# First projections placed between the transposes of the first batch's normalisation, with the x ring in other buffers

### What does this kernel compute?

```python
xn = _layernorm(x, axis=-1)                     # x: (16, 2048, 1024) f32
q, k, v = (split_heads(xn @ W + b) for W, b in ((Wq, bq), (Wk, bk), (Wv, bv)))   # 16 heads of 64
att = softmax(where(causal, q @ k.T / sqrt(64), -inf))
s = _layernorm(merge_heads(att @ v) @ Wo + bo) * gamma + beta
g = silu((silu(xn @ wg.T) * (xn @ wu.T)) @ wd.T)  # integer weights times 1/127, hidden 3072
return x + s * g
```

### What does the change do?

The first batch's transposes of tiles 6 to 15 each get one group of unit 0 (two pieces) behind them; the order of unit 0's groups goes by the tiles that they read, and its bounds come later. ScalarE and VectorE evacuate those groups within their normalisation loops. The first four weight preparations stand at earlier tiles. The x ring and the normalised tiles of the first batch lie in the buffers of the second set of K, Q and V. The new order of groups and bounds holds in both batches, the interleaving in the first alone.

```diff
--- before.py
+++ after.py
@@ -43,12 +43,18 @@
 HALF_POS = [0, 1, 1, 2, 3, 4, 5, 5, 6, 7, 8, 9, 10, 11, 11, 12, 13, 14, 15, 16, 17, 18, 19, 19]
 BOUND_BEFORE = {11: "mk", 17: "mq", 19: "tr", 21: "ng"}
 
+BOUND_BEFORE_0 = {25: "mk", 27: "mq", 29: "tr", 31: "ng"}
+GROUPS_0 = [("k", 0), ("q", 0), ("v", 0), ("v", 1), ("k", 1), ("q", 1), ("v", 2), ("v", 3),
+            ("k", 2), ("q", 2), ("v", 4), ("k", 3), ("q", 3), ("v", 5), ("v", 6), ("v", 7)]
+
+BETWEEN = 10
+
 
 def slot_groups(u):
+    if u == 0:
+        return GROUPS_0
     g = [("k", tc) for tc in range(4)] + [("q", tc) for tc in range(4)]
-    if u == 0:
-        g += [("v", j) for j in range(8)]
-    elif u < 7:
+    if u < 7:
         g += [("v", j) for j in (range(4) if u % 2 else range(4, 8))]
     return g
 
@@ -68,8 +74,9 @@
         for h in range(max(24, 2 * len(groups))):
             d = 0 if u == 0 else HALF_POS[h]
             gi = h // 2
-            if h in BOUND_BEFORE:
-                key = (u, BOUND_BEFORE[h], 0)
+            bound = BOUND_BEFORE if u else BOUND_BEFORE_0
+            if h in bound:
+                key = (u, bound[h], 0)
                 bank[key] = (gi + 1) % 2
                 before[key] = held[bank[key]]
                 number[key] = n
@@ -118,7 +125,7 @@
             PREP.append(_w)
 NPREP = len(PREP)
 
-PREP_AFTER = {(0, "q", 1): 4, (0, "v", 1): 5}
+PREP_AFTER = {(0, "q", 3): 4, (0, "v", 5): 5}
 
 
 def old_weights(w):
@@ -310,8 +317,9 @@
     OH = [AR[:, 66560 + i * 1024:67072 + i * 1024] for i in range(2)]
     OL = [AR[:, 67072 + i * 1024:67584 + i * 1024] for i in range(2)]
 
-    XT = [f32(i * 2048, 1024) for i in range(4)]
-    XN = [f32(57344 + i * 2048, 1024) for i in range(2)]
+
+    XT = [[f32(at + i * 2048, 1024) for i in range(4)] for at in (36864, 0)]
+    XN = [[f32(at + i * 2048, 1024) for i in range(2)] for at in (20480, 57344)]
 
 
 
@@ -410,15 +418,15 @@
                 n = b * 16 + tt
                 if tt > 3:
                     sp.wait_ge(a_xn, n - 3)
-                sp.dma_start(out=XT[n % 4][:, :], in_=x_rows(x_in, b, tt)).then_inc(ld_x[n % 4], 16)
+                sp.dma_start(out=XT[b][n % 4][:, :], in_=x_rows(x_in, b, tt)).then_inc(ld_x[n % 4], 16)
 
             for b in range(B_PER_CORE):
 
                 if b == 0:
                     for tt in range(16):
                         rows(b, tt)
-                        if tt in (2, 3, 9, 10):
-                            raw(b, (2, 3, 9, 10).index(tt))
+                        if tt in (1, 2, 6, 7):
+                            raw(b, (1, 2, 6, 7).index(tt))
                     for n in range(4, 6):
                         raw(b, n)
 
@@ -575,7 +583,7 @@
                         ins.then_inc(t_pj, 1)
                 elif kind in ("mk", "mq"):
 
-                    pe.wait_ge(a_sq, b * 64 + u * 8 + (4 if kind == "mk" else 8))
+                    pe.wait_ge(a_sq, b * 64 + u * 8 + (8 if kind == "mq" else 4 if u else 7))
                     for tc in range(4):
                         ins = pe.matmul(bank[tc * 32:(tc + 1) * 32, 0:512], blk_s[:, 0:32],
                                         (SQK if kind == "mk" else SQQ)[:, tc * 512:(tc + 1) * 512],
@@ -666,7 +674,7 @@
                     for j in range(4):
                         dc = q * 4 + j
                         ins = pe.transpose(bank[:, j * 128:(j + 1) * 128],
-                                           XN[tt % 2][:, dc * 128:(dc + 1) * 128], idf_s[:, :])
+                                           XN[b][tt % 2][:, dc * 128:(dc + 1) * 128], idf_s[:, :])
                     ins.then_inc(t_xt, 1)
 
             pe.wait_ge(ld_const, 80)
@@ -675,11 +683,14 @@
                 if b == 0:
                     for tt in range(16):
                         turned(b, tt)
+                        if tt > 5:
+                            for key, half in SLOT0[2 * tt - 12:2 * tt - 10]:
+                                piece(b, key, half)
                 else:
 
                     pe.wait_ge(a_sg, NBLK * 4)
 
-                for key, half in SLOT0:
+                for key, half in SLOT0[0 if b else 2 * BETWEEN:]:
                     piece(b, key, half)
                 pe.wait_ge(v_xlo, 32 * (b + 1))
                 for g in range(NPOS + 1):
@@ -813,12 +824,15 @@
                             act.wait_ge(t_o, b * NBLK * 4)
                         if tt > 2:
                             act.wait_ge(t_xt, b * 32 + (tt - 2) * 2)
-                        act.activation(XN[(tt - 1) % 2][:, :], XT[(n - 1) % 4][:, :], AF.Identity,
+                        act.activation(XN[b][(tt - 1) % 2][:, :], XT[b][(n - 1) % 4][:, :], AF.Identity,
                                        bias=nb_s[:, tt - 1:tt], scale=rs_s[:, tt - 1:tt]).then_inc(a_xn, 1)
                     if tt > 1:
                         xhi(b, tt - 2)
-                    if tt in (4, 6, 12, 14):
-                        prep(b, (4, 6, 12, 14).index(tt))
+                    at = (4, 6, 12, 14) if b else (3, 4, 6, 7)
+                    if tt in at:
+                        prep(b, at.index(tt))
+                    if b == 0 and tt > 8:
+                        evac(b, SLOT0_DONE[tt - 9])
 
             act.wait_ge(ld_const, 80)
             for b in range(B_PER_CORE):
@@ -827,7 +841,7 @@
                     act.wait_ge(v_eps, 1)
                     normalise(0)
 
-                for key in SLOT0_DONE:
+                for key in SLOT0_DONE[0 if b else BETWEEN - 1:]:
                     evac(b, key)
                     if key in PREP_AFTER:
                         prep(b, PREP_AFTER[key])
@@ -996,7 +1010,7 @@
                         ve.wait_ge(ld_x[n % 4], 16 * (n // 4 + 1))
                         for q in range(2):
                             ve.bn_stats(st_s[:, tt * 12 + q * 6:tt * 12 + q * 6 + 6],
-                                        XT[n % 4][:, q * 512:(q + 1) * 512]).then_inc(v_bn, 1)
+                                        XT[b][n % 4][:, q * 512:(q + 1) * 512]).then_inc(v_bn, 1)
                         ve.wait_ge(v_bn, n * 2 + 2)
                         ve.bn_aggr(mv_s[:, tt * 2:tt * 2 + 2], st_s[:, tt * 12:tt * 12 + 12]).then_inc(v_ag, 1)
                     if tt > 2:
@@ -1006,8 +1020,11 @@
                         ve.wait_ge(a_rs, n + 1)
                         ve.scalar_tensor_tensor(nb_s[:, tt:tt + 1], mv_s[:, tt * 2:tt * 2 + 1], -1.0,
                                                 rs_s[:, tt:tt + 1], AL.mult, AL.mult).then_inc(v_nb, 1)
-                    if tt in (5, 7, 13, 15):
-                        prep(b, (5, 7, 13, 15).index(tt))
+                    at = (5, 7, 13, 15) if b else (4, 5, 7, 8)
+                    if tt in at:
+                        prep(b, at.index(tt))
+                    if b == 0 and tt > 8:
+                        low(b, SLOT0_DONE[tt - 9])
 
             ve.memset(eps_s[:, :], 1e-5).then_inc(v_eps, 1)
             ve.wait_ge(ld_const, 80)
@@ -1016,7 +1033,7 @@
                 if b == 0:
                     normalise(0)
 
-                for key in SLOT0_DONE:
+                for key in SLOT0_DONE[0 if b else BETWEEN:]:
                     if key[1] in ("k", "q", "v"):
                         low(b, key)
                     else:
```

### What does the profiler show before the change?

The page is one execution under the profiler, slowest core; times in us unless marked ns, Lnnn a source line. Parts: engine busy times, 40 slices in busy tenths (PEclk is TensorE's granted clock), DMA queues, the critical chain, the costliest instruction groups (busy, mean ns, idle before and its releaser), DMA issues.

```text
span 4632.5 us, 88595 instructions; the slowest of 8 cores (4614.5 to 4632.5 us)
## 1 busy us (share of the span) xinstructions
PE 4399.3 (95%) x33728; PEld 2676.9 (58%) x33728; DVE 2093.6 (45%) x3337; ACT 1489.9 (32%) x2460; POOL 23.9 (1%) x52
## 2 busy tenths in 40 slices
PE   7999999986999999999999999999879999999998
PEld 4544444433776667766754444444346776667765
DVE  5576666676312222222346676666752312222222
ACT  5344444455211111111244444444551111111111
POOL 0000000000000000000000000000000000000000
PEclk9999999999999999999999999999999999999999
DMA  3222222113554454534521010100034453444542
GB/s 107 47 53 60 51 50 43 31 36 84 171 172 127 133 169 153 174 121 143 181 90 31 24 35 26 31 26 17 19 110 164 160 178 128 132 169 153 177 132 99
DMA packets 188736, 464.20 MB, mean 100 GB/s; under 512 B 22690, under 2 KB 55716, under 8 KB 187556
## 3 DMA queue, kind: packets, MB, share of 16 engines
q1 hardware_dynamic: 186788, 439.67, 29.6%
q0 software_dynamic: 1536, 18.88, 2.6%
HBM read 427.00 MB, written 52.43 MB: 103 GB/s over the span
## 4 chain that ended last, share of the span: by engine, by line
PE 82%; issue 5%; DVE 5%; ACT 4%; DMA 3%; SPq 1%; DVEq 0%; ACTq 0%
PE ps_sc L713 26%; PE ps_j L559 13%; PE ps_sc L727 7%; PE ps_j L746 7%; PE ps_o L641 6%; PE ps_j L570 6%; PE ps_sc L614 6%; PE ps_s L746 3%; PE ps_o L746 3%; PE ps_s L651 2%; ACT arena_r L859 2%; DVE arena_r L1063 2%; DMA arena_r<-scr_gu 2%; DVE arena_r L962 0%; ACT arena_r L869 0%
## 5 line engine op out<-in xcount | busy, mean ns | idle before, releaser
L713 PE MATMUL ps_sc<-arena_x,arena_r 128*128 128x256 bf16 x12288 | 1357.3, 274 | 38.8 <-DVE arena_r L1115 17.6
L713 PEld LDWEIGHTS ps_sc<-arena_x,arena_r 128*128 128x128 bf16 x12288 | 1205.8, 98 | 190.8 <-issue 44.3
L859 ACT ACTIVATE arena_r<-ps_sc,negm_s 128x1024 f32<-128x1024 f32 (+2 forms) x640 | 599.9, 983 | 906.9 <-PE ps_sc L614 849.4
L1115 DVE SCALAR_TENSOR_TENSOR arena_r<-ps_sc,arena_r 128x256 f32<-128x256 f32 x384 | 162.9, 425 | 1470.6 <-PE ps_sc L713 942.2
L559 PE MATMUL ps_j<-arena_x,arena_r 128*128 128x512 bf16 x3072 | 697.8, 381 | 19.9 <-DVE arena_r L962 16.1
L1063 DVE TENSOR_TENSOR arena_r<-arena_r 128x1024 bf16<-128x1024 f32 (+2 forms) x640 | 653.3, 1059 | 5.6 <-ACT arena_r L869 0.4
L1057 DVE CAST arena_r<-arena_r 128x1024 bf16<-128x1024 f32 (+2 forms) x616 | 375.7, 611 | 457.6 <-ACT arena_r L859 419.7
L559 PEld LDWEIGHTS ps_j<-arena_x,arena_r 128*128 128x128 bf16 x3072 | 286.1, 98 | 398.8 <-issue 77.1
L641 PE MATMUL ps_o<-arena_r 128*64 128x512 bf16 (+3 forms) x3840 | 421.2, 355 | 58.9 <-DVE arena_r L1063 51.2
L911 ACT ACTIVATE arena_r<-ps_sc 128x256 f32<-128x256 f32 x384 | 146.8, 383 | 989.1 <-PE ps_sc L713 988.9
L614 PE MATMUL ps_sc<-arena_r 64*128 64x512 bf16 (+3 forms) x3840 | 410.7, 347 | 13.6 <-ACT arena_r L859 13.6
(11 more groups left out here) (69 smaller groups left out, 2375.7 us busy)
## 6 DMA issues: line engine op xcount, KB each, us to landing
arena_r<-scr_gu SPq DMA_DIRECT2D x384, 512.0 KB, 7.1
arena_r<-scr_wd SPq DMA_DIRECT2D x384, 256.0 KB, 2.6
arena_r<-x SPq DMA_DIRECT2D x64, 512.0 KB, 5.6
arena_r<-sums SPq DMA_DIRECT2D x256, 64.0 KB, 2.0
scr_o<-arena_r SPq DMA_DIRECT2D x128, 128.0 KB, 1.9
arena_r<-scr_o SPq DMA_DIRECT2D x32, 512.0 KB, 6.7
y<-arena_r SPq DMA_DIRECT2D x32, 512.0 KB, 3.0
scr_gu<-wgu POOLq DMA_DIRECT2D x24, 512.0 KB, 5.2
```

Source lines behind the costliest of these rows:

```text
L713: ins = pe.matmul(bank[:, 0:BT], GU[n % RING][:, at:at + 128], x_of(dc)[:, tok:tok + BT], start=i == 0, stop=i == 15)
L859: act.activation(PF32[h][:, 512 - n0:512 + n1], psc[:, h * 1024 + 512 - n0:h * 1024 + 512 + n1], AF.Exp, bias=negm_s[:, (u % 2) * 2 + h:(u ...
L1115: ve.scalar_tensor_tensor(HF[hc % 2][:, :], pb[2 + hc % 2][:, 0:BT], 1.0 / 127.0, SIL[hc % 2][:, :], AL.mult, AL.mult).then_inc(v_h, 1)
```

### How long did it take before?

| | |
|---|---|
| median of three runs | 4633.81 us |
| lowest of them | 4631.2 us |
| the profiled execution's own time | 4634.84 us |
| span of its slowest core (core 3) | 4632.5 us |
| spans of the eight cores | 4614.5 to 4632.5 us |
| mean granted TensorE clock of the cores | 0.985 to 0.992 |
| TensorE busy | 4399.3 us, 95% |
| VectorE busy, ScalarE busy | 2093.6 us, 1489.9 us |

### Faster or slower?

Run time stayed within half a per cent, down by 0.39%.

The change makes the kernel faster by 0.4%: the ratio of the time with it to the time before is 0.9961, with a 95% interval of 0.9944 to 0.9977. Of 4633.81 us that is 18.1 us (10.7 to 25.9). The ratio is that of the executions in which no die ran at a lower clock (4613.14 and 4614.55 us with the change, 4631.2 and 4633.81 us before); the medians over all executions, 4670.77 and 4743.7 us, are not compared. The profiled execution has a span of 4611.6 us on its slowest core.

What follows compares the result with a forecast made beforehand. TensorE was to replace ScalarE as the bound from tile 6 on; 11.4 us of closed waits, less small costs for preparation and bounds, gave net about 10 us: 4633.8 - 10 = 4624 us, range 4613 to 4637.

Steps and rivals of the forecast that it cites:

- what bounds the stretch: First batch's normalisation: ScalarE paces the transposes before the change; with groups between, TensorE is the bound from tile 6 on.
- the closed waits: TensorE's waits before tiles 7 to 15 of the first batch close: 9 x 1.26 = 11.4 us gained.
- nothing is paid back later: Evacuations fit into TensorE's 7.3 us a tile, so bank waits should not show; small costs leave net about 10 us.
- wait for a bank between the groups: Needs the evacuation two tiles back; about 3.3 us of ScalarE and VectorE work against 7.3 us, so should not show.
- the earlier weight preparation and the later bounds: One more preparation before tile 6, 1.05 us on ScalarE or 1.2 us on VectorE; perhaps a short wait between last groups.
- it stays: The 11.4 us of closed waits are all on the path, since nothing but projections follows the first batch's transposes.
- 1.94 us as the price of a tile: From tile 6 on, TensorE needs 1.94 us of transposes plus a 5.4 us projection group, 7.3 us a tile.

### Why was the prediction right in its direction and too small by half?

The main cause of the measured 18.1 us: with a projection group behind each tile, TensorE no longer waits for ScalarE, and because the groups keep it busy its clock stays at 2.4 GHz, at which the transposes take half the time. These are its rows before on core 3, from tile 6 to the first group (start, length, instructions, idle before):

```profile
34.52 1.94 PE L668 MATMUL ps_sc<-idf_s,arena_r 128*128 128x128 f32 x8 [1.69 <-ACT arena_r L816]
38.14 1.94 PE L668 MATMUL ps_sc<-idf_s,arena_r 128*128 128x128 f32 x8 [1.68 <-ACT arena_r L816]
40.90 1.94 PE L668 MATMUL ps_sc<-idf_s,arena_r 128*128 128x128 f32 x8 [0.81 <-ACT arena_r L816]
43.65 1.94 PE L668 MATMUL ps_sc<-idf_s,arena_r 128*128 128x128 f32 x8 [0.81 <-ACT arena_r L816]
46.41 1.94 PE L668 MATMUL ps_sc<-idf_s,arena_r 128*128 128x128 f32 x8 [0.82 <-ACT arena_r L816]
49.43 1.94 PE L668 MATMUL ps_sc<-idf_s,arena_r 128*128 128x128 f32 x8 [1.08 <-ACT arena_r L816]
53.06 1.94 PE L668 MATMUL ps_sc<-idf_s,arena_r 128*128 128x128 f32 x8 [1.68 <-ACT arena_r L816]
56.78 1.94 PE L668 MATMUL ps_sc<-idf_s,arena_r 128*128 128x128 f32 x8 [1.78 <-ACT arena_r L816]
60.60 1.94 PE L668 MATMUL ps_sc<-idf_s,arena_r 128*128 128x128 f32 x8 [1.89 <-ACT arena_r L816]
62.70 1.94 PE L668 MATMUL ps_sc<-idf_s,arena_r 128*128 128x128 f32 x8 [0.15 <-issue]
64.43 25.77 PE L559 MATMUL ps_j<-arena_x,arena_r 128*128 128x512 bf16 x113
```

A tile with nothing to wait for behind it takes 64.43 - 62.70 = 1.73 us there, so tile 6 was issued at 34.52 + 1.73 = 36.25 us. From then to the first group at 64.43 us, the nine tiles from 7 to 15 cost TensorE 28.2 us: 10.7 us of waits and 9 x 1.94 = 17.5 us of transposes. With the change they cost 7.9 us between the groups (0.87 or 0.88 us each). That is 10.7 us from the waits and 9.6 us from the transposes. Of the 9.6 us, 9 x (1.73 - 0.87) = 7.7 us is the clock; the other 1.9 us is the end of each tile's transposes, 0.21 us, which what follows now overlaps. Tile 6 started 2.9 us later on that core (34.52 and 37.37 us), 1.7 us of it because its first tile came later in that execution (15.66 and 17.33 us). That leaves 17.4; the first scores of core 3 came 17.7 us earlier (150.8 and 133.1 us). This division is worked out from the timelines; no run has the groups between the tiles at the low clock.

- **Right: what bounds the stretch.** The prediction said that ScalarE paces the transposes and that TensorE becomes the bound from tile 6 on. The 15 waits for ScalarE became 7, none of them after tile 6.
- **Right: the closed waits.** It put them at 9 x 1.26 = 11.4 us; they were 10.7 us on core 3, in eight waits for ScalarE and 0.15 us before tile 15.
- **Right: nothing is paid back later.** It saw no wait for a bank between the groups, and the trace has none there. It charged about 1.4 us for the earlier weight preparation and the later bounds; from the first tile's transposes to tile 6's it now takes 20.18 us, where it took 18.84 us (means of the cores), so 1.3 us more, and between the last groups no wait appeared.
- **Right: it stays.** The 18.1 us at the first score matmul are found again at the end, 18.1 us by the ratio; that the two agree to the digit is chance, since the ratio's interval is 10.7 to 25.9 us.
- **Wrong: 1.94 us as the price of a tile.** The step that failed is "from there TensorE needs 1.94 + 5.4 = 7.3 us a tile". It carried the transposes' time from a stretch at the low clock into one in which TensorE never idles, so that the sum gave nothing for the transposes. There a tile takes 0.87 + 5.2 = 6.1 us. This one term is 9.6 us on core 3; less the 0.7 us by which the waits were smaller and the 1.5 us by which tile 6 came later there than charged, it makes the forecast 10 into that core's 17.4 us.

The trace of before could have told it. The clock line of the page, and core 3's windows, show no low clock at the start only because that core's first record comes later; core 0 shows 0.52 from 22.8 to 62 us. On core 3 itself the second batch's transposes, which stand between feed-forward matmuls, had another price. The view of that source line in the kernel before, from 2200 to 2400 us (min, median, max ns, first and last start):

```profile
L668 PE MATMUL ps_sc<-idf_s,arena_r x128: 272/273/302, 2301.2 to 2350.2; 128*128 128x128 f32 x128
```

In the first batch one took 418 to 449 ns on that core. The two levels of the clock are what the Trainium skill states in "TensorE: Matmul & The Clock Gate", Part 1, "The HAM clock gate": the default is the throttled level, 1.2 GHz, and activity releases it to 2.4 GHz. This case's trace agrees, with 0.52 on core 0 in the stretch of transposes and waits and 1.00 once groups filled it.

The two parts do not come apart. With unused matmuls in the waits of the old kernel the clock was 1.00 and the transposes took 1.06 us, but the first scores came only 0.6 us earlier and the ratio was 0.9994 (0.9982 to 1.0006), because ScalarE still set when the next tile came: from the first tile to the last it took 47.5 us, and 47.2 us before. With all groups back behind the transposes, and the rest as changed, the first scores came 0.7 us later than before. With five groups between, not ten, they came 6.0 us earlier than before, a third of the gain from four tiles where the change has nine: the first group starts at the low clock in either case, and the waits before the last tiles were only 3.9 us there.

What stays open: the ring and the order were not undone each by itself. Together with the preparations they brought nothing (0.7 us later, with 1.9 us between the cores), and the interleaving can't do without the new ring, since the first groups write into the old ring's buffers.

### What carries over to other kernels?

When work is moved into the waits of an engine whose clock depends on its activity, price both the moved work and the work that was waiting at the clock of the new stretch; a duration measured between waits belongs to those waits. Look for the same instruction elsewhere in the trace, in a busy stretch, and take its time from there. A faster instruction is worth time only where its engine is the bound: the same clock, got with filler in the old order, moved the first scores by 0.6 us, less than the cores differ.

### What did the runs show of the hardware?

A core's clock record can start late, and the rows before it then read 1.00: in the kernel before, cores 2 to 5 read 1.00 over transposes at 1.94 us a tile, and core 0 reads 0.52 over transposes of the same length. Durations of one instruction at two places are the surer sign.

Waits of only 0.8 to 1.9 us between bursts of 1.94 us went with the low level: on core 0 of the kernel before the granted clock was 0.50 from 24.1 to 64.9 us. With the change the clock rose during the first group, which no wait preceded: 6.30 us for that group on core 3, 5.34 for the next of its kind. With unused matmuls between the tiles of the old kernel it stayed at 1.00 from 18 to 64 us, although waits of 0.7 to 1.1 us were left between some tiles. Transposes alone had raised it too, but not held it. On core 0 of the kernel before, tiles 2 and 3:

```profile
21.55 1.07 PE L668 MATMUL ps_sc<-idf_s,arena_r 128*128 128x128 f32 x8 [0.85 <-ACT arena_r L816]
24.28 1.94 PE L668 MATMUL ps_sc<-idf_s,arena_r 128*128 128x128 f32 x8 [1.66 <-ACT arena_r L816]
```
